# Another order of loads, masks and output weights in a gated cross-attention layer with routed experts on eight cores

## The chip, the cores and the metric

The kernel runs on the 8 NeuronCores of one Trainium2 chip. Each core computes two of the sixteen batches and exchanges nothing with the others. The time is in device microseconds (us) and is that of the slowest core. The engines are PE (TensorE, matmuls), DVE (VectorE), ACT (ScalarE), POOL (GpSimd) and SP, which only issues DMAs here.

## What is computed

One layer: cross-attention with a gate, then a feed-forward part of routed and shared experts with a second gate. All data are float32.

```python
# x, ctx: 16 x 128 x 128; mask: 16 x 1 x 128 x 128; 16 heads of 8
v, k, q = proj(ctx, Wv, bv), proj(ctx, Wk, bk), proj(layernorm(x), Wq, bq)
scores = q @ v^T / sqrt(8); scores = where(mask == 0, -1e9, scores)
a = (softmax(scores) @ k) merged over heads @ Wo.T + bo
x = x + tanh(g_xattn) * a
h = layernorm(x)
w = top 2 of 8 experts by sigmoid(h @ gate.T), grouped, scaled by 2.5
x = x + tanh(g_ffn) * (routed(relu(h @ up)^2 @ down, w) + shared(h))
```

The scores are formed of queries and values, and the probabilities weigh the keys.

## The kernel before

Every instruction is placed by hand: each engine has a list of its own, in the order of the code, and engines meet only at semaphores (`wait_ge`, `then_inc`). The two batches of a core (j = 0 and 1) go through the same steps, interleaved. PSUM has eight banks of 512 float32, called `bank(j, g)` with four for each batch; nearly every bank has several uses one after another, and part of the waits exist only for that.

**Loads.** SP issues `xq_sb` (x, query weights and small vectors, 208 KB), the masks (128 KB), `cv_sb` (context, value and key weights, 256 KB), waits until `cv_sb` is there, and issues `ffn_sb` (output weights, gate, `up`, 576 KB) and `down_sb` (384 KB).

**Start.** PE first runs seven matmuls of zeros (`keep_busy`, L444). Then it transposes x of batch 0 (L448), centres the query weights (L452), spreads the query bias (L455), transposes x of batch 1 and projects the queries of both (L459). DVE takes mean and variance of each transposed x (L692 to L700), POOL raises the variance to the power -1/2 (`inverse_deviation`, L287), and DVE builds the queries (L708). POOL turns the masks into numbers to be added (L283, 0 or a large negative one): batch 0's before the powers and batch 1's behind them.

**First scores.** The sixteen heads are four groups g of four heads i; a group has one bank, in which its four heads stand side by side. `put_mask(j, g)` (L484) opens a bank with the mask, spread over the four heads, as a full-array matmul of 512 columns in bfloat16. `scores(j)` (L498) adds sixteen matmuls on 32 rows each, four groups at a time beside each other. A float32 matmul stands as two records in the trace. DVE takes a maximum per query and head from each bank (L731); these maxima go into free columns of the queries.

**Between the two score blocks** PE projects the keys (`project_keys`, L466) into `bank(1, 1)`, and puts the four masks of batch 1. The mask in that bank waits until ACT has copied the keys (L370).

**Second scores.** PE transposes the queries with the maxima (L479), ACT (batch 0) or DVE (batch 1) spreads them over the heads, PE puts the masks again, now as the transposed matrix (`put_mask_shifted`, L510), and adds the scores less the maximum (L517); `mask_last` (L532) is the mask of the last group. ACT takes the exponentials (L375). Then PE forms the sums of the probabilities with ones (denominators) and with keys (L540).

**Output weights.** `centre_out_weights` (L506, L507) stands on PE behind batch 1's `mask_last` and projects a bias and the centred output weights into `bank(0, 2)`; `out_weights` on DVE (L737, L739) scales both by the gate, POOL adds the bias to x (L303). What follows (residual, output projection, second layer norm, router, experts) is not touched but for the names of tiles.

Of the kernel before, what the change touches and what calls it, by code (L numbers as in the profile page):

```python
# [8 lines left out]
ALU = mybir.AluOpType  # L9
# [29 lines left out]
WARM_UP = 7  # L39
# [9 lines left out]
def columns(parts):  # L49

    at, cols = 0, {}
    for name, n in parts:
# [11 lines left out]
FFN_COLS, FFN_WIDTH = columns((("wo_n", P), ("wo", P), ("gate", EXPERTS), ("gate_b", EXPERTS),  # L64
                               ("before", EXPERTS * EXPERTS), ("pad", 48), ("up", FEATURES)))


def build(nc, xq_w, cv_w, masks, ffn_w, down_w, out):
    ctx = ExitStack()
    with ctx:  # L70
# [9 lines left out]
        ffn_sb = sb("ffn_sb", [P, FFN_WIDTH])  # L80
# [77 lines left out]
        def ffn_c(name):  # L158
            return ffn_sb[:, FFN_COLS[name][0]:FFN_COLS[name][1]]
# [23 lines left out]
        def k_ps(j):  # L183
            return bank(1, 1, j * P, P)
# [4 lines left out]
        def wo_nc_ps():  # L189
            return bank(0, 2, 2 * P, P)  # L190

        def out_bias_ps():
            return bank(0, 2, 3 * P, 1)
# [21 lines left out]
        def routed_ps(j):  # L215
# [3 lines left out]
        s_xq, s_cv, s_masks, s_ffn, s_down = (sem(f"s_{n}_in") for n in ("xq", "cv", "masks", "ffn", "down"))  # L219
# [15 lines left out]
        (s_keys, s_wo_nc_ps, s_wo_nc, s_out_bias, s_x_biased) = (  # L235
            sem(f"s_{n}") for n in ("keys", "wo_nc_ps", "wo_nc", "out_bias", "x_biased"))
# [14 lines left out]
        @block.sync  # L251
        def _(sp):
            sp.dma_start(xq_sb[:, :], xq_w[:, :]).then_inc(s_xq, 16)
            sp.dma_start(mask_in[:, :, :], masks[:, :, :]).then_inc(s_masks, 16)
            sp.dma_start(cv_sb[:, :], cv_w[:, :]).then_inc(s_cv, 16)
            sp.wait_ge(s_cv, 16)
            sp.dma_start(ffn_sb[:, :], ffn_w[:, :]).then_inc(s_ffn, 16)
            sp.dma_start(down_sb[:, :], down_w[:, :]).then_inc(s_down, 16)
            for j in range(LOCAL):
                sp.wait_ge(s_x2, j + 1)  # L260
                sp.dma_start(out[:, j, :], x2[:, j, :]).then_inc(s_out[j], 16)
            for j in range(LOCAL):
                sp.wait_ge(s_out[j], 16)

        @block.gpsimd
        def _(pool):
# [24 lines left out]
            pool.wait_ge(s_masks, 16)  # L291
            mask(0)
            pool.wait_ge(s_power, 1)
            for j in range(LOCAL):
                inverse_deviation(j)
            mask(1)
# [3 lines left out]
            pool.wait_ge(s_ffn, 16)  # L300
            pool.tensor_scalar(wo_scaled[:, :], ffn_c("wo"), tanh_g[:, 0:1], None, ALU.mult).then_inc(s_wo_scaled, 1)
# [32 lines left out]
        def _(act_e):  # L334
# [83 lines left out]
            copy_keys(1)  # L418
            queries_with_max(0)
# [22 lines left out]
        def _(pe):  # L442
            def keep_busy():
                pe.matmul(bank(1, 3), warm[:, :], warm[:, :].unsqueeze(1).to_broadcast([P, IN_GROUP, P]),  # L444
                          start=True, stop=True)
# [36 lines left out]
            def put_mask(j, g):  # L482
                pe.wait_ge(s_mask, j + 1)
                pe.matmul(bank(j, g), ident16[:, :], mask_add[:, j, :].unsqueeze(1).to_broadcast([P, IN_GROUP, P]),  # L484
                          start=True, stop=False)

            def scores(j):
# [3 lines left out]
                for i in range(IN_GROUP):  # L491
                    if i == PAIR:
                        pe.wait_ge(s_q_first[j][1], 1)
                        pe.wait_ge(s_vB, j + 1)
                    v = vA if i < PAIR else vB
                    for g in range(GROUPS):
                        rows = slice(g * QUAD, (g + 1) * QUAD)
                        last = pe.matmul(bank(j, g, i * P, P), q_first[rows, j, i, :], v[rows, j, :], start=False,  # L498
                                         stop=(i == IN_GROUP - 1), tile_position=(g * QUAD, 0))
                        if i == IN_GROUP - 1:  # L500
                            last.then_inc(s_scores, 1)

            def centre_out_weights():
                pe.wait_ge(s_ffn, 16)
                pe.wait_ge(s_probs, 3)
                pe.matmul(out_bias_ps(), ffn_c("wo"), xq_c("bk"), start=True, stop=True)  # L506
                pe.matmul(wo_nc_ps(), ffn_c("wo_n"), neg_centre[:, :], start=True, stop=True).then_inc(s_wo_nc_ps, 1)  # L507
# [52 lines left out]
            def residual(j):  # L560
                pe.wait_ge(s_probs, GROUPS * (j + 1))
                pe.wait_ge(s_x_biased, 1)
                pe.wait_ge(s_wo_nc, 1)
# [10 lines left out]
            def gate_logits(j):  # L574
                pe.wait_ge(s_ncT, j + 1)
                pe.matmul(logits_ps(j), ncT[:, j, :], ffn_c("gate"), start=True, stop=True).then_inc(s_logits, 1)

            def feed_up(j, n):
                pe.wait_ge(s_ncT, j + 1)
                for c in range(*FEATURE_PARTS[n]):  # L580
                    last = pe.matmul(up_ps(j, c, c + 1), ffn_c("up")[:, c * P:(c + 1) * P], ncT[:, j, :],  # L581
# [26 lines left out]
            for _ in range(WARM_UP):  # L608
                keep_busy()
# [19 lines left out]
            transpose_queries(1)  # L629
            scores(0)  # L630
            project_keys()
            put_mask(1, 2)
            pe.wait_ge(s_vB, LOCAL)
            put_mask(1, 0)
            pe.wait_ge(s_keys, LOCAL)
            put_mask(1, 1)
            pe.wait_ge(s_q_first[1][1], 1)
            put_mask(1, 3)
# [14 lines left out]
            centre_out_weights()  # L653
# [35 lines left out]
        def _(dve):  # L689
# [43 lines left out]
            def out_weights():  # L733

                dve.wait_ge(s_wo_nc_ps, 1)
                dve.wait_ge(s_bos, 1)
                dve.tensor_scalar(out_bias[:, :], out_bias_ps(), tanh_g[:, 0:1], bo_scaled[:, :], ALU.mult, ALU.add)\  # L737
                    .then_inc(s_out_bias, 1)
                dve.tensor_scalar(wo_nc[:, :], wo_nc_ps(), tanh_g[:, 0:1], None, ALU.mult).then_inc(s_wo_nc, 1)  # L739

# [31 lines left out]
            def bias_choices(j):  # L772
# [3 lines left out]
                                  ffn_c("gate_b").rearrange(halves, n=2), ALU.add).then_inc(s_router[j], 1)  # L776
# [29 lines left out]
            def break_ties(j):  # L806

                before = ffn_c("before").rearrange("p (e o) -> p e o", e=EXPERTS)
# [51 lines left out]
            out_weights()  # L860
# [127 lines left out]
```

## Time and profile before

| | us |
|---|---|
| median of 3 runs (lowest to highest) | 37.45 (37.32 to 37.47) |
| the profiled execution | 37.44 |
| its span on the slowest core (3) | 35.7 |
| spans of all cores | 34.8 to 35.7 |
| busy on the slowest core: PE, DVE, ACT, POOL | 30.3, 20.7, 15.8, 9.6 |

The span goes from the first to the last instruction of a core; the 1.7 us beside it lie outside. All times below are from the profile of this one execution, and on core 3 if no other is named. The profile page gives the totals, the timeline every instruction with its start and duration. The duration of a matmul includes a fixed latency after its last column; the time that it costs PE in a row of matmuls is the distance to the next one's start.

### The profile page before, as it was taken

How to read it: one execution, taken by the hardware profiler on the slowest of the kernel's cores; microseconds unless marked ns; L12 is line 12 of the kernel's file. 1: busy time of each engine (PE TensorE's matmuls, PEld its weight loads, DVE VectorE, ACT ScalarE, POOL GpSimd, SP SyncE). 2: the span in 40 equal slices, each digit the busy share in tenths (PEclk: the TensorE clock that was granted, in tenths of full speed). 3: DMA queues.
4: the chain of work that ended last, by engine and by line, in shares of the span. 5: the costliest groups of instructions: out<-in, count | busy, mean ns of one | idle time of the engine just before them, and what ended most of it. 6: DMA issues, size and time to landing. Idle time of an engine off the chain costs nothing.

```text
span 35.7 us, 909 instructions; the slowest of 8 cores (34.8 to 35.7 us)
## 1 busy us (share of the span) xinstructions
PE 30.3 (85%) x344; PEld 21.9 (61%) x344; DVE 20.7 (58%) x71; ACT 15.8 (44%) x41; POOL 9.6 (27%) x30
## 2 busy tenths in 40 slices
PE   0899999994998999999999999999999935889100
PEld 0333789370981773753758996679999915669000
DVE  0830077648369959937102697553599899865300
ACT  1951132019914009379519910050769899440000
POOL 3830905880006000000000810027018224306100
PEclk9999999999999999999999999999999999999999
DMA  0089902078962000000000000000000000000220
GB/s 0 2 204 220 156 5 92 0 144 294 360 217 86 0 18 0 0 0 0 0 0 0 0 18 0 0 0 0 0 0 9 0 0 0 0 0 18 73 67 6
DMA packets 1012, 1.78 MB, mean 50 GB/s; under 512 B 112, under 2 KB 624, under 8 KB 1008
## 3 DMA queue, kind: packets, MB, share of 16 engines
q1 hardware_dynamic: 1008, 1.72, 18.5%
q8 instruction: 3, 0.05, 0.6%
q14 instruction: 1, 0.01, 0.1%
HBM read 1.59 MB, written 0.13 MB: 48 GB/s over the span
## 4 chain that ended last, share of the span: by engine, by line
PE 76%; ACT 9%; issue 4%; DVE 3%; DVEq 0%
PE ps L540 11%; PE ps L444 9%; PE ps L517 8%; PE ps L581 7%; PE ps L498 6%; PE ps L484 5%; PE ps L602 3%; PE ps L594 3%; PE ps L459 3%; ACT relu L394 2%; PE ps L565 2%; PE ps L466 2%; PE ps L510 2%; PE ps L571 2%; PE ps L532 2%
## 5 line engine op out<-in xcount | busy, mean ns | idle before, releaser
L731 DVE TENSOR_REDUCE q_sb<-ps 128x4 f32<-128x512 f32 x8 | 5.0, 682 | 1.3 <-PE ps L498 1.3
L375 ACT ACTIVATE probsT<-ps 128x512 f32<-128x512 f32 x8 | 4.1, 602 | 2.0 <-PE ps L517 2.0
L444 PE MATMUL ps<-warm 128*128 128x512 bf16 x7 | 3.2, 630 | 1.0 <-DVE warm L843 1.0
L581 PE MATMUL ps<-ncT,ffn_sb 128*128 128x128 f32 x24 | 3.5, 282 | 0.0
L602 PE MATMUL ps<-down_sb,act_w 128*128 128x128 f32 x16 | 2.5, 290 | 1.1 <-DVE act_w L833 0.9
L303 POOL TENSOR_SCALAR x_biased<-xq_sb,out_bias 128x256 f32<-128x256 f32 x1 | 0.9, 932 | 8.4 <-DVE out_bias L737 8.4
L581 PEld LDWEIGHTS ps<-ncT,ffn_sb 128*128 128x128 f32 x24 | 3.0, 193 | 0.0
L602 PEld LDWEIGHTS ps<-down_sb,act_w 128*128 128x128 f32 x16 | 2.0, 190 | 1.4 <-DVE act_w L833 1.4
L484 PE MATMUL ps<-mask_add,ident 128*128 128x512 bf16 x8 | 2.6, 438 | 0.1
L540 PE MATMUL ps<-probsT,keys 128*32 128x128 f32 x64 | 2.5, 276 | 0.0
L307 POOL TENSOR_TENSOR rstd<-var_eps,power 128x1 f32<-128x1 f32 x2 | 1.1, 560 | 4.9 <-DVE var_eps L761 4.9
L444 PEld LDWEIGHTS ps<-warm 128*128 128x128 bf16 x7 | 0.9, 140 | 2.4 <-issue 1.4
L540 PE MATMUL ps<-probsT,ones 128*32 128x128 f32 x64 | 2.3, 276 | 0.0
L394 ACT ACTIVATE relu<-ps 128x256 f32<-128x256 f32 (+1 forms) x4 | 2.0, 488 | 0.7 <-PE ps L581 0.6
L744 DVE RECIPROCAL inv_den<-ps 128x128 f32<-128x128 f32 x2 | 1.9, 958 | 0.5 <-PE ps L540 0.5
L692 DVE BATCH_NORM_STATS2 stat<-ps 128x6 f32<-128x128 f32 x2 | 0.6, 299 | 2.7 <-PE ps L448 2.7
L400 ACT ACTIVATE act<-relu 128x256 f32<-128x256 f32 (+1 forms) x4 | 2.1, 520 | 0.1
L361 ACT ACTIVATE q_top<-ps,xq_sb 128x128 f32<-128x128 f32 x4 | 1.1, 368 | 2.2 <-PE ps L479 2.2
L517 PE MATMUL ps<-q_top,vA 32*128 32x256 f32 x16 | 1.9, 426 | 0.1
L540 PEld LDWEIGHTS ps<-probsT,ones 128*32 128x32 f32 x64 | 1.6, 109 | 0.5 <-issue 0.4
L498 PE MATMUL ps<-vA,q_first 32*128 32x128 f32 x32 | 1.5, 296 | 0.5 <-ACT vA L346 0.5
L498 PEld LDWEIGHTS ps<-vA,q_first 32*128 32x128 f32 x32 | 1.1, 185 | 1.2 <-ACT vA L346 0.9
(108 smaller groups left out, 64.3 us busy)
## 6 DMA issues: line engine op xcount, KB each, us to landing
ffn_sb<-ffn_w SPq DMA_DIRECT2D x1, 576.0 KB, 4.2
down_sb<-down_w SPq DMA_DIRECT2D x1, 384.0 KB, 5.0
cv_sb<-cv_w SPq DMA_DIRECT2D x1, 256.0 KB, 4.7
xq_sb<-xq_w SPq DMA_DIRECT2D x1, 208.0 KB, 2.7
mask_in<-masks SPq DMA_DIRECT2D x1, 128.0 KB, 2.4
out<-x SPq DMA_DIRECT2D x2, 64.0 KB, 1.6
```

Source lines behind the costliest of these rows:

```text
L375: act_e.activation(probsT[:, j, g, :, :].rearrange("p i q -> p (i q)"), bank(j, g), ACT.Exp).then_inc(s_probs, 1)
L394: act_e.activation(relu[:, j, a:b, :].rearrange("p c t -> p (c t)"), up_ps(j, a, b), ACT.Relu, scale=-1.0)\
L400: act_e.activation(act[:, j, a:b, :].rearrange("p c t -> p (c t)"), relu[:, j, a:b, :].rearrange("p c t -> p (c t)"), ACT.Square).then_inc ...
L444: pe.matmul(bank(1, 3), warm[:, :], warm[:, :].unsqueeze(1).to_broadcast([P, IN_GROUP, P]), start=True, stop=True)
L484: pe.matmul(bank(j, g), ident16[:, :], mask_add[:, j, :].unsqueeze(1).to_broadcast([P, IN_GROUP, P]), start=True, stop=False)
L498: last = pe.matmul(bank(j, g, i * P, P), q_first[rows, j, i, :], v[rows, j, :], start=False, stop=(i == IN_GROUP - 1), tile_position=(g * ...
L517: done = pe.matmul(bank(j, g, n * PAIR * P, PAIR * P), (vA, vB)[n][rows, j, :], q_top[rows, j, n * PAIR:(n + 1) * PAIR, :], start=(n == 0 ...
L540: done = pe.matmul(ps[i * QUAD:(i + 1) * QUAD, place:place + P], of(g, i), probsT[:, j, g, i, :], start=first, stop=last, tile_position=(0 ...
L581: last = pe.matmul(up_ps(j, c, c + 1), ffn_c("up")[:, c * P:(c + 1) * P], ncT[:, j, :], start=True, stop=True)
L602: last = pe.matmul(routed_ps(j), act_w[:, j, c, :], down_sb[:, c * P:(c + 1) * P], start=(c == 0), stop=(c == ROUTED_CHUNKS - 1))
L731: dve.tensor_reduce(tops, bank(j, g).rearrange("p (n i k) -> p n i k", n=2, k=P), AX.X, ALU.max).then_inc(s_max, 1)
L744: dve.reciprocal(inv_den[:, j, :], bank(j, 1, 0, P)).then_inc(s_inv, 1)
```

## The change

**Loads.** `cv_sb` is issued second and the masks third. `ffn_sb` is split: `out_sb` (output weights, gate, tie table, 192 KB) is issued fourth, without a wait, and `up_sb` (384 KB) and `down_sb` behind the wait for `cv_sb`.

**Start.** Five matmuls of zeros in place of seven. Both transposes of x come first. The four masks of batch 0 no longer stand there; two `keep_busy` matmuls do, one before and one behind the wait for the bias. POOL takes the powers first and batch 0's mask behind them.

**Masks behind the scores.** For batch 0 the scores open the banks and the masks are added and close them, so that it is now the four masks that release DVE's maxima.

**Output weights early.** Their two projections come behind those of the keys, ahead of batch 1's scores; all of these now go to `bank(0, 0)` and wait for batch 0's first maximum, and for the load of `out_sb`. ACT and no longer DVE scales them, behind its copies of the keys and ahead of its work on batch 0's queries. The third shifted mask of batch 0 waits for the copies of the keys and for the scaled output weights, since it takes their bank.

The core of the diff:

```diff
-WARM_UP = 7
+WARM_UP = 5
         def k_ps(j):
-            return bank(1, 1, j * P, P)
+            return bank(0, 0, j * P, P)
...
             sp.dma_start(xq_sb[:, :], xq_w[:, :]).then_inc(s_xq, 16)
+            sp.dma_start(cv_sb[:, :], cv_w[:, :]).then_inc(s_cv, 16)
             sp.dma_start(mask_in[:, :, :], masks[:, :, :]).then_inc(s_masks, 16)
-            sp.dma_start(cv_sb[:, :], cv_w[:, :]).then_inc(s_cv, 16)
+            sp.dma_start(out_sb[:, :], out_w[:, :]).then_inc(s_wo, 16)
             sp.wait_ge(s_cv, 16)
-            sp.dma_start(ffn_sb[:, :], ffn_w[:, :]).then_inc(s_ffn, 16)
+            sp.dma_start(up_sb[:, :], up_w[:, :]).then_inc(s_up_in, 16)
...
+            def out_weights():
+
+                act_e.wait_ge(s_k_ps, 1)
+                act_e.wait_ge(s_bos, 1)
+                act_e.activation(out_bias[:, :], out_bias_ps(), ACT.Identity, bias=bo_scaled[:, :], scale=tanh_g[:, 0:1])\
+                    .then_inc(s_out_bias, 1)
+                act_e.activation(wo_nc[:, :], wo_nc_ps(), ACT.Copy, scale=tanh_g[:, 0:1]).then_inc(s_wo_nc, 1)
...
-            def project_keys():
+            def project_keys_and_centre_out_weights():
+                pe.wait_ge(s_max, 1)
                 for j in range(LOCAL):
-                    last = pe.matmul(k_ps(j), cv_c("ctx")[:, j * P:(j + 1) * P], cv_c("wk"), start=True, stop=True)
-                last.then_inc(s_k_ps, 1)
+                    pe.matmul(k_ps(j), cv_c("ctx")[:, j * P:(j + 1) * P], cv_c("wk"), start=True, stop=True)
+                pe.wait_ge(s_wo, 16)
+                pe.matmul(out_bias_ps(), out_c("wo"), xq_c("bk"), start=True, stop=True)
+                pe.matmul(wo_nc_ps(), out_c("wo_n"), neg_centre[:, :], start=True, stop=True).then_inc(s_k_ps, 1)
...
             transpose_x(0)
+            transpose_x(1)
             centre_query_weights()
             query_bias()
-            transpose_x(1)
             project_queries(0)
             project_queries(1)
-            pe.wait_ge(s_ident16, 1)
-            put_mask(0, 1)
+            keep_busy((0, 1))
             pe.wait_ge(s_bq, 1)
-            put_mask(0, 2)
-            pe.wait_ge(s_stat, 1)
-            put_mask(0, 0)
-            pe.wait_ge(s_stat, 2)
-            put_mask(0, 3)
+            keep_busy((0, 1))
             transpose_queries(0)
...
             transpose_with_max(0)
-            for g in range(GROUPS - 1):
-                put_mask_shifted(0, g)
+            put_mask_shifted(0, 1)
+            put_mask_shifted(0, 2)
+            pe.wait_ge(s_keys, LOCAL)
+            pe.wait_ge(s_wo_nc, 1)
+            put_mask_shifted(0, 0)
             shifted_scores(0)
```

What this moves on the engines is shown at four places. In these rows `ps` is PSUM, `warm` the zeros, `ident` an identity (the bfloat16 one with masks), and x2 a count of instructions.

PE from the start to the first scores, before:

```order
L444 MATMUL ps<-warm 128x512 x7
L448 MATMUL ps<-ident,xq_sb 128x128
L452 MATMUL ps<-xq_sb,neg_centre 128x128
L455 MATMUL ps<-ident,xq_sb 128x128
L448 MATMUL ps<-ident,xq_sb 128x128
L459 MATMUL ps<-wq_c,xq_sb 128x128 x2
L484 MATMUL ps<-mask_add,ident 128x512 x4
L471 MATMUL ps<-ident,q_sb 128x128
L473 MATMUL ps<-ident,q_sb 128x128
L462 MATMUL ps<-cv_sb 128x256
L471 MATMUL ps<-ident,q_sb 128x128
```

PE from the start to the first scores, now:

```order
L455 MATMUL ps<-warm 128x512 x5
L459 MATMUL ps<-ident,xq_sb 128x128 x2
L463 MATMUL ps<-xq_sb,neg_centre 128x128
L466 MATMUL ps<-ident,xq_sb 128x128
L470 MATMUL ps<-wq_c,xq_sb 128x128 x2
L455 MATMUL ps<-warm 128x512 x2
L485 MATMUL ps<-ident,q_sb 128x128
L487 MATMUL ps<-ident,q_sb 128x128
L473 MATMUL ps<-cv_sb 128x256
L485 MATMUL ps<-ident,q_sb 128x128
```

Two of the seven zero matmuls have gone, two new ones and no masks stand between the projections and the transposes of the queries, and the second transpose of x has moved ahead.

PE from batch 0's scores to batch 0's shifted masks, before:

```order
L498 MATMUL ps<-vA,q_first 128x128 x8
L498 MATMUL ps<-vB,q_first 128x128 x8
L466 MATMUL ps<-cv_sb 128x128 x2
L484 MATMUL ps<-mask_add,ident 128x512 x4
L498 MATMUL ps<-vA,q_first 128x128 x8
L498 MATMUL ps<-vB,q_first 128x128 x8
L479 MATMUL ps<-ident,q_sb 128x128 x2
```

The same place now:

```order
L514 MATMUL ps<-vA,q_first 128x128 x8
L514 MATMUL ps<-vB,q_first 128x128 x8
L498 MATMUL ps<-mask_add,ident 128x512 x8
L478 MATMUL ps<-cv_sb 128x128 x2
L480 MATMUL ps<-xq_sb,out_sb 128x1
L481 MATMUL ps<-neg_centre,out_sb 128x128
L514 MATMUL ps<-vA,q_first 128x128 x8
L514 MATMUL ps<-vB,q_first 128x128 x8
L493 MATMUL ps<-ident,q_sb 128x128 x2
```

All eight masks stand between the two score blocks, and the two projections of the output weights have come in behind those of the keys.

PE from batch 1's shifted scores on, before:

```order
L517 MATMUL ps<-q_top,vA 128x256 x4
L517 MATMUL ps<-q_top,vB 128x256 x4
L532 MATMUL ps<-ident,mask_add 128x512
L506 MATMUL ps<-xq_sb,ffn_sb 128x1
L507 MATMUL ps<-neg_centre,ffn_sb 128x128
L540 MATMUL ps<-probsT,ones 32x128 x12
```

The same place now:

```order
L528 MATMUL ps<-q_top,vA 128x256 x4
L528 MATMUL ps<-q_top,vB 128x256 x4
L543 MATMUL ps<-ident,mask_add 128x512
L551 MATMUL ps<-probsT,ones 32x128 x12
L551 MATMUL ps<-probsT,keys 32x128 x12
```

The last mask is followed at once by the sums with ones.

SP's loads, as one piece of the difference (the widths are in 4-byte columns):

```order
-L253 DMA xq_sb<-xq_w 128x416
-L254 DMA mask_in<-masks 128x256
+L252 UNCONDITIONAL_BRANCH
+L254 DMA xq_sb<-xq_w 128x416
 L255 DMA cv_sb<-cv_w 128x512
-L257 DMA ffn_sb<-ffn_w 128x1152
-L258 DMA down_sb<-down_w 128x768
-L261 DMA out<-x 128x128 x2
+L256 DMA mask_in<-masks 128x256
+L257 DMA out_sb<-out_w 128x384
+L259 DMA up_sb<-up_w 128x768
+L260 DMA down_sb<-down_w 128x768
```

The masks and the context have changed places, and one load has become two with the wait between them.

## Rows read from the trace of the kernel before

**Rows 1.** The page: granted clock by slice of a fortieth; share of the waits' chain
```profile
PEclk9999999999999999999999999999999999999999
...
PE 76%; ACT 9%; issue 4%; DVE 3%; DVEq 0%
```

**Rows 2.** Spans of the cores: us from first to last instruction, mean granted clock
```profile
core 0: 34.8 us, clock 1.000
...
core 3: 35.7 us, clock 1.000
```

**Rows 3.** Timeline, core 3, start: start us, us, engine, line, operation, tiles
```profile
1.04 3.17 PE L444 MATMUL ps<-warm 128*128 128x512 bf16 x7 [1.04 <-DVE warm L843]
...
3.47 0.20 ACT L411 ACTIVATE tanh_g<-xq_sb 128x2 f32<-128x2 f32 x1 [1.19 <-DMA xq_sb<-xq_w]
...
3.81 0.67 POOL L283 TENSOR_SCALAR mask_add<-mask_in 128x128 bf16<-128x128 int32 x1
...
4.46 0.30 DVE L692 BATCH_NORM_STATS2 stat<-ps 128x6 f32<-128x128 f32 x1 [2.34 <-PE ps L448]
...
4.88 0.28 ACT L337 ACTIVATE wq_c<-ps 128x128 f32<-128x128 f32 x1 [1.21 <-PE ps L452]
...
6.23 1.44 PE L484 MATMUL ps<-mask_add,ident 128*128 128x512 bf16 x4
...
6.44 0.33 SPq L257 DMA_DIRECT2D ffn_sb<-ffn_w  x1
...
7.50 0.27 PE L471 MATMUL ps<-ident,q_sb 128*128 128x128 f32 x1
...
7.92 0.63 ACT L354 ACTIVATE q_first<-ps,xq_sb 128x128 f32<-128x128 f32 x2 [2.33 <-PE ps L473]
...
8.95 0.39 PE L498 MATMUL ps<-vA,q_first 32*128 32x128 f32 x4 [0.52 <-ACT vA L346]
```

**Rows 4.** Timeline of core 0, PE: the first masks and scores
```profile
5.76 1.03 PE L484 MATMUL ps<-mask_add,ident 128*128 128x512 bf16 x4
...
8.07 0.73 PE L498 MATMUL ps<-vA,q_first 32*128 32x128 f32 x16 [0.52 <-ACT vA L346]
```

**Rows 5.** Timeline of core 4, ACT: the first use of xq
```profile
3.77 0.20 ACT L411 ACTIVATE tanh_g<-xq_sb 128x2 f32<-128x2 f32 x1 [1.49 <-DMA xq_sb<-xq_w]
```

**Rows 6.** Timeline of core 3, the middle, between the two score blocks
```profile
10.05 0.71 PE L466 MATMUL ps<-cv_sb 128*128 128x128 f32 x4
10.14 2.48 DVE L731 TENSOR_REDUCE q_sb<-ps 128x4 f32<-128x512 f32 x4 [0.92 <-PE ps L498]
...
10.60 1.31 PE L484 MATMUL ps<-mask_add,ident 128*128 128x512 bf16 x4
...
10.80 0.45 ACT L370 ACTIVATE keys<-ps 128x128 f32<-128x128 f32 x2 [0.86 <-PE ps L466]
11.30 0.17 PEld L484 LDWEIGHTS ps<-mask_add,ident 128*128 128x128 bf16 x2 [0.60 <-ACT keys L370]
...
11.84 0.73 PE L498 MATMUL ps<-vA,q_first 32*128 32x128 f32 x16
...
12.94 0.44 PE L479 MATMUL ps<-ident,q_sb 128*128 128x128 f32 x2
...
13.22 0.81 PE L510 MATMUL ps<-ident,mask_add 128*128 128x512 bf16 x3
```

**Rows 7.** Timeline of core 3, the end of the middle
```profile
18.51 0.39 PE L532 MATMUL ps<-ident,mask_add 128*128 128x512 bf16 x1
...
18.59 2.06 ACT L375 ACTIVATE probsT<-ps 128x512 f32<-128x512 f32 x4 [1.17 <-PE ps L517]
...
19.27 0.86 PE L540 MATMUL ps<-probsT,ones 128*32 128x128 f32 x24
...
20.50 0.89 PEld L540 LDWEIGHTS ps<-probsT,ones 128*32 128x32 f32 x32
```

**Rows 8.** DMA issues: tile, queue, count, KB each, median us to landing
```profile
cv_sb<-cv_w SPq DMA_DIRECT2D x1, 256.0 KB, 4.7
```

More of the change, by code:

```diff
@@ L63, with build @@
 CV_COLS, CV_WIDTH = columns((("ctx", LOCAL * P), ("wv", P), ("wk", P)))
-FFN_COLS, FFN_WIDTH = columns((("wo_n", P), ("wo", P), ("gate", EXPERTS), ("gate_b", EXPERTS),
-                               ("before", EXPERTS * EXPERTS), ("pad", 48), ("up", FEATURES)))
-def build(nc, xq_w, cv_w, masks, ffn_w, down_w, out):
+OUT_COLS, OUT_WIDTH = columns((("wo_n", P), ("wo", P), ("gate", EXPERTS), ("gate_b", EXPERTS),
+                               ("before", EXPERTS * EXPERTS), ("pad", 48)))
+def build(nc, xq_w, cv_w, masks, out_w, up_w, down_w, out):
     ctx = ExitStack()
@@ L189, in wo_nc_ps @@
         def wo_nc_ps():
-            return bank(0, 2, 2 * P, P)
+            return bank(0, 0, 2 * P, P)
         def out_bias_ps():
-            return bank(0, 2, 3 * P, 1)
+            return bank(0, 0, 3 * P, 1)
         def x1_ps(j):
@@ L216, in routed_ps @@
             return bank(j, 3, 0, P)
-        s_xq, s_cv, s_masks, s_ffn, s_down = (sem(f"s_{n}_in") for n in ("xq", "cv", "masks", "ffn", "down"))
+        s_xq, s_cv, s_masks, s_wo, s_up_in, s_down = (sem(f"s_{n}_in") for n in ("xq", "cv", "masks", "wo", "up", "down"))
         s_out = [sem(f"s_out{j}") for j in range(LOCAL)]
@@ L234, in build @@
             sem(f"s_{n}") for n in ("scores", "max", "q_top_ps", "shifted", "probs"))
-        (s_keys, s_wo_nc_ps, s_wo_nc, s_out_bias, s_x_biased) = (
-            sem(f"s_{n}") for n in ("keys", "wo_nc_ps", "wo_nc", "out_bias", "x_biased"))
+        (s_keys, s_wo_nc, s_out_bias, s_x_biased) = (
+            sem(f"s_{n}") for n in ("keys", "wo_nc", "out_bias", "x_biased"))
         (s_den, s_sums, s_inv, s_attnT, s_x1_ps, s_ncT_ps, s_x1, s_ncT, s_logits) = (
@@ L295, in _ @@
                 inverse_deviation(j)
+            pool.wait_ge(s_masks, 16)
+            mask(0)
             mask(1)
@@ L418, in _ @@
             copy_keys(1)
+            out_weights()
             queries_with_max(0)
@@ L442, in _, with keep_busy @@
         def _(pe):
-            def keep_busy():
-                pe.matmul(bank(1, 3), warm[:, :], warm[:, :].unsqueeze(1).to_broadcast([P, IN_GROUP, P]),
+            def keep_busy(b):
+                pe.matmul(bank(*b), warm[:, :], warm[:, :].unsqueeze(1).to_broadcast([P, IN_GROUP, P]),
                           start=True, stop=True)
@@ L483, in put_mask @@
                 pe.wait_ge(s_mask, j + 1)
-                pe.matmul(bank(j, g), ident16[:, :], mask_add[:, j, :].unsqueeze(1).to_broadcast([P, IN_GROUP, P]),
-                          start=True, stop=False)
+                done = pe.matmul(bank(j, g), ident16[:, :], mask_add[:, j, :].unsqueeze(1).to_broadcast([P, IN_GROUP, P]),
+                                 start=(j > 0), stop=(j == 0))
+                if j == 0:
+                    done.then_inc(s_scores, 1)
             def scores(j):
@@ L497, in scores @@
                         rows = slice(g * QUAD, (g + 1) * QUAD)
-                        last = pe.matmul(bank(j, g, i * P, P), q_first[rows, j, i, :], v[rows, j, :], start=False,
-                                         stop=(i == IN_GROUP - 1), tile_position=(g * QUAD, 0))
-                        if i == IN_GROUP - 1:
+                        last = pe.matmul(bank(j, g, i * P, P), q_first[rows, j, i, :], v[rows, j, :],
+                                         start=(j == 0 and i == 0), stop=(j > 0 and i == IN_GROUP - 1),
+                                         tile_position=(g * QUAD, 0))
+                        if j > 0 and i == IN_GROUP - 1:
                             last.then_inc(s_scores, 1)
[L503 to L507, printed above, removed]
             def put_mask_shifted(j, g):
@@ L859, in _ @@
             queries_with_max(1)
-            out_weights()
             invert(0)
@@ L980 @@
         in_maps.append({n: np.ascontiguousarray(arrays[n])
-                        for n in ("xq_w", "cv_w", "masks", "ffn_w", "down_w")})
+                        for n in ("xq_w", "cv_w", "masks", "out_w", "up_w", "down_w")})
     nc = bacc.Bacc("TRN2", target_bir_lowering=False, num_devices=1)
```

50 lines of the change are left out of this document (23 added, 27 removed).

## The prediction, made before the changed kernel was run

> **What bounds the kernel now.** Read first the spans of the cores and the line of the granted clock. The time is that of the slowest core: core 3 spans 35.7 us, core 0 only 34.8 [rows 2], with the same instructions. The clock column shows full speed in every slice [rows 1], but the durations say otherwise: a warm-up matmul of 512 columns takes 0.43 us (seven begin every 0.43, 3.17 in all [rows 3]), which is 1.2 GHz, while a mask of the same 512 columns later takes 0.216 (three of L510 in 0.81, that is 0.38 for one and 0.216 for each further one [rows 6]), which is 2.4 GHz. So the clock rises somewhere on the way, and on each core at another time: on core 0 before its first masks (four in 1.03, that is 0.38 and three times 0.216 [rows 4]), on core 3 within them (four in 1.44 [rows 3]). That is why core 3 begins its score matmuls at 8.95 [rows 3] and core 0 at 8.07 [rows 4]: 0.88 of the 0.9 between their spans. From there on all cores run the same way, so the slowest is the one whose start is the slowest.
>
> Next comes the chain of waits: PE 76% of it [rows 1]. In the start it goes through data arriving (ACT sees xq at 3.47, on core 4 at 3.77 [rows 3, 5]), but PE is in its warm-up matmuls until 4.2 and its first transpose is finished only for DVE at 4.46; then come ACT's copy of the centred query weights (4.88), the projections, four masks from 6.23 to 7.50, the transposes of the queries at 7.50, and from 7.92 ACT, which splits them by heads and makes vA [rows 3]. The first scores start 1.03 after that. In the middle, PE works through, but for one stall, between the scores of batch 0 (end 10.05) and those of batch 1 (start 11.84) [rows 6], and PE, not DVE, is late: DVE's four maxima take 2.48 from 10.14 and end at 12.62, and PE comes to the transposes that need them only at 12.94, after batch 1's scores [rows 6]. So whatever PE does between the two score blocks is paid in full. Later PE has hardly a gap.
>
> **The change, part by part.** All sums start from the profiled execution: span 35.7, time 37.44, against a median of 37.45, so the two can be used as one.
>
> Start of PE. Two warm-ups less: at 0.43 each PE is free at 3.14 and not at 4.0. It cannot use all of that, since xq is seen at 3.47 [rows 3]. With 0.1 for PE to see it and another 0.1 for a weight load that nothing hides, the first transpose ends at about 3.9 in the array and not at 4.21; the second transpose now follows at once (0.21) and the centring (0.43) ends at 4.52, where it ended at 4.64. So on this core the centred weights, the projection and what follows come 0.12 earlier: PE is through the projections at 6.11 for 6.23. Then stood four masks, two at 0.43 and two at 0.216, up to 7.50; now two filler matmuls, 0.86 at the low clock, up to 6.97. The queries of DVE do not hold this back: statistics start at about 4.1 for 4.46, so POOL's power is through 0.3 earlier and the first queries are ready by 6.5. Sum for core 3: 0.53 earlier, if its clock rises at the same moment as before. Core 4 gets its xq 0.3 later [rows 5] and gains 0.2 to 0.3. Bounds: at most the two warm-ups, 0.86; at least 0.1, for a core whose xq is late and whose clock rises late. I take 0.35: between 0.53 (the clock as before) and 0.18, because PE now stands still from 3.14 to 3.57 just ahead of the stretch in which the clock rose on core 0, and a core that misses its rise there does the two transposes of the queries (0.11 each at the high clock, twice that at the low) and part of the fillers slowly. **-0.35**.
>
> Loads. cv goes second, masks third, the output weights (192 KB) fourth; up and down follow when cv has landed. In the trace cv as the third load takes 4.7 us from its issue [rows 8], and SP, which waits for it, goes on at 6.44 [rows 3]; as the second it can hardly be later, and PE needs it only at 7. The masks, if they inherit the third place's 6.4, are converted by POOL at 0.67 each [rows 3] by 7.8, and PE wants the first at 9.7. Free, with 1.9 us of cover for the first. wo lands behind them, needed at about 11.9. Costed at nothing; a mask later than 9.7 would be paid one for one. SP's wait for cv holds up only up and down, whose tiles are used only by the experts, at the very end.
>
> Between the scores. Before: from 10.05 to 11.84, 1.79 in all, made of 0.55 for the keys, four masks, and a stall in which PE waits for ACT's copies of the keys (its weight load had been idle 0.60 when it came at 11.30 [rows 6]). Now: eight masks, the first 0.23 and seven at 0.216, 1.74; the two key projections, four passes of 0.111 (L466: four in 0.71 with a first load of 0.1 and the last one's 0.16 of latency), 0.44; the two projections of the output weights with the change to row tiles behind them, 0.54, which is what stands between 18.73, where the last mask's 0.216 is over, and 19.27 [rows 7]. Sum 2.72. The stall is gone, four masks and the output weights have come in: **+0.93**. DVE starts its maxima 0.3 later, behind the first mask (its end is 0.38 after its start, and a little), ends at 2.9 after the scores, and PE asks at 3.8: hidden. The key projections overwrite bank 0 and wait for the first maximum, at 1.1 after the scores, where PE comes at 1.74: hidden. ACT now does the copies of the keys (0.45 [rows 6]) and out_weights behind them (some 0.5, by a 128x128 activation of 0.28 [rows 3]) from 2.8 to 3.75, and is free before it is given the transposes at 4.3. The wait in front of the third shifted mask ends at 3.8 and PE arrives there at 4.5: hidden; queued behind it are all shifted scores.
>
> The end of the middle. The output weights no longer stand behind the second batch's last mask: from that mask's start at 18.51 to the sums at 19.27 are 0.76 [rows 7], and it will be 0.31, the mask's 0.216 and 0.1 for a first load that nothing hides: **-0.45**. What is late next? The exponentials end at 20.65 (18.59 and 2.06), and of the second batch's sums of ones, which begin at 20.50 and take 0.22 a group, the fourth group needs the last [rows 7]: 21.16 less 0.45 is 20.71. It just fits; were it not, 0.05. DVE loses two small operations that nothing waits for, POOL's x_biased comes long before it is wanted.
>
> Sum: 37.44 - 0.35 + 0.93 - 0.45 = 37.57.
>
> A rule that speaks against the change: the weight loads of masks run beside the matmul before them, as the pitch of 0.216 shows [rows 6]. The Trainium skill (TensorE: Matmul & The Clock Gate, Part 3, The mechanism) says that a weight load overlaps matmuls in flight only where the row group differs. By that rule each of the eight full-array masks would show its load of about 0.1, 0.8 in all, and the time would be 38.4; the trace does not bear it out, and it gets 1 in 100 within the last rival below.
>
> **The rivals.** (1) The start gives all of its 0.53 and a little more: xq is early on the slowest core and the clock rises as before. 37.3 to 37.45. For it: core 3 has its xq at 3.47 [rows 3] and would gain the 0.53. Against: the slowest of eight decides, and the late ones differ from run to run. (2) Faster than before beyond the bound: the front would have to give 0.7 or more, near the whole 0.86; 37.1. Against it stands xq at 3.47. (3) Slower: the pause of PE ahead of the transposes delays the rise of the clock on the slowest core, beyond the point where the fillers (0.86 slow, 0.43 fast) and the query transposes are run. It happens in the stretch 3.1 to 7.5; its price is 0.2 for the transposes, and up to 0.2 where the value projection too (0.43 fast) shows; it decides once the rise comes later than about 7.3. The start then gives 0.15 and the time is 37.44 - 0.15 + 0.48 = 37.77. For it: core 3 shows that a rise at 7.05 occurs with PE busy throughout. (4) The change does not do what it says: masks, wo or ACT's longer queue arrive after PE, or loads show; each tenth is paid, 38 and more. Against: the covers above.
>
> **How the numbers follow.** Forecast, 37.45 to 37.7: 0.48. Rival 1: 0.15. Rival 2: 0.08. Rival 3, 37.7 to 37.9: 0.24. Rival 4: 0.05. A measurement of this kernel tells 0.5% from no change, that is 37.26 and 37.64. Faster: rival 2, 0.08. Same: rival 1 and three quarters of the forecast, 0.51. Slower: the rest of the forecast and rivals 3 and 4, 0.41. The range 37.3 to 37.9 leaves out rival 2, rival 4 and a little of rival 3.
>
> **What would show it.** In the changed profile: PE's first transpose at about 3.7 and DVE's statistics at 4.1; the first scores on the slowest core at 8.6, by 0.35 earlier (rival 3: 8.8); from the last scores of batch 0 to the first of batch 1 2.7 us, with eight masks at 0.216 and no wait; ACT's out_weights done before the transposes reach it; from the second batch's last mask to the sums 0.31; from the first scores to the end the 35.7 - 8.95 = 26.8 of before plus 0.48, 27.25. The forecast is wrong if that last number differs by over 0.1 (the middle is misread) or if the slowest core's first scores lie outside 8.4 to 8.85 (the start is).

## The result, and the profile after

| us | before | changed |
|---|---|---|
| median of 6 runs each | 37.39 | 38.88 |
| lowest to highest | 37.0 to 37.69 | 38.67 to 39.62 |
| the profiled execution | 37.44 | 39.62 |
| its span on the slowest core | 35.7 (core 3) | 37.6 (core 2) |

The ratio is 1.0404 (95% interval 1.0343 to 1.0464): 4% slower, where 37.57 was forecast, and outside the range of 37.3 to 37.9. The profiled execution is the longest of the six; in the other five the longest core spans 36.8 to 37.0. The ratios leave out executions that the comparison takes for disturbed, and for some kernels here these are executions with a late clock, so spans of single executions stand beside them.

Where [rows 2] had cores between 34.8 and 35.7, the spans now fall into two groups. The view of the cores' spans, changed kernel:

```profile
core 0: 35.3 us, clock 1.000
...
core 2: 37.6 us, clock 1.000
...
core 5: 36.8 us, clock 1.000
core 6: 35.0 us, clock 1.000
```

Cores 0, 4 and 6 take 35.0 to 35.3 and the five others 36.8 to 37.6. The page's two lines that answer to [rows 1], the granted clock by slice and the chain of waits:

```profile
PEclk9999999999999999999999999999999999999999
...
PE 71%; DMA 9%; ACT 6%; issue 4%; DVE 2%; DVEq 0%
```

The clock column still says full speed everywhere, and as before the durations must be asked. New in the chain is DMA with 9%: the chain now goes through the arrival of xq, which seven warm-ups had covered.

The timeline of core 6, PE in the start (start, duration, engine, line, operation, tiles; in brackets the idle time before and what ended it):

```profile
3.61 0.66 PE L459 MATMUL ps<-ident,xq_sb 128*128 128x128 f32 x2 [0.25 <-DMA xq_sb<-xq_w]
...
5.06 0.79 PE L470 MATMUL ps<-wq_c,xq_sb 128*128 128x128 f32 x4
5.69 0.59 PE L455 MATMUL ps<-warm 128*128 128x512 bf16 x2
...
6.49 0.60 PE L473 MATMUL ps<-cv_sb 128*128 128x256 f32 x2
...
7.76 0.73 PE L514 MATMUL ps<-vA,q_first 32*128 32x128 f32 x16 [0.57 <-ACT vA L348]
```

And core 2, the slowest:

```profile
1.87 1.49 PE L455 MATMUL ps<-warm 128*128 128x512 bf16 x3
4.35 0.66 PE L459 MATMUL ps<-ident,xq_sb 128*128 128x128 f32 x2 [1.00 <-DMA xq_sb<-xq_w]
...
5.81 1.22 PE L470 MATMUL ps<-wq_c,xq_sb 128*128 128x128 f32 x4
6.82 1.06 PE L455 MATMUL ps<-warm 128*128 128x512 bf16 x2
...
8.10 1.06 PE L473 MATMUL ps<-cv_sb 128*128 128x256 f32 x2
...
9.76 1.15 PE L514 MATMUL ps<-vA,q_first 32*128 32x128 f32 x16 [0.38 <-issue]
```

The same instructions take 0.79 or 1.22, 0.59 or 1.06, 0.60 or 1.06, 0.73 or 1.15: the first number of each pair is the high clock or nearly so, the second the low one. On core 6 the clock rises within the projections, on core 2 only after the first scores have begun. The bracket of core 2's first transpose shows what is different ahead of it: PE stood still for 1 us, waiting for xq. (The bracket counts from the end of the last zeros with their latency, 3.36; counted from 3.14, where the next matmul could have begun, the stop is 1.21. Below, a stop is counted from there.) The trace also holds a record of the granted clock. It begins only with full clock, and the page's column counts the time ahead of it, which has no record, as full speed. It begins at these times, beside the first transpose and the first scores of the same core:

| core | first transpose | full clock from | first scores | span |
|---|---|---|---|---|
| 0, 4, 6 | 3.66, 3.60, 3.61 | 6.2, 5.7, 5.3 | 8.08, 7.97, 7.76 | 35.3, 35.2, 35.0 |
| 5 | 3.71 | 10.0 | 9.11 | 36.8 |
| 7 | 4.07 | 9.8 | 9.47 | 36.9 |
| 1 | 4.24 | 8.9 | 9.64 | 36.9 |
| 3 | 4.23 | 10.5 | 9.63 | 37.4 |
| 2 | 4.35 | 10.7 | 9.76 | 37.6 |
| before, all eight | 4.00 | 4.0 to 7.05 | 8.0 to 8.95 | 34.8 to 35.7 |

The middle, core 6, the place of [rows 6]:

```profile
8.87 1.90 PE L498 MATMUL ps<-mask_add,ident 128*128 128x512 bf16 x8
9.30 2.48 DVE L743 TENSOR_REDUCE q_sb<-ps 128x4 f32<-128x512 f32 x4 [1.31 <-PE ps L498]
...
10.61 0.61 PE L478 MATMUL ps<-cv_sb 128*128 128x128 f32 x4
...
11.05 0.28 PE L480 MATMUL ps<-xq_sb,out_sb 128*128 128x1 f32 x2
...
11.59 0.73 PE L514 MATMUL ps<-vA,q_first 32*128 32x128 f32 x16
11.70 0.45 ACT L372 ACTIVATE keys<-ps 128x128 f32<-128x128 f32 x2 [2.98 <-PE ps L481]
...
12.27 0.38 ACT L381 ACTIVATE wo_nc<-ps,tanh_g 128x128 f32<-128x128 f32 x1
...
12.97 0.81 PE L521 MATMUL ps<-ident,mask_add 128*128 128x512 bf16 x3
13.17 0.63 ACT L363 ACTIVATE q_top<-ps,xq_sb 128x128 f32<-128x128 f32 x2 [0.53 <-PE ps L493]
```

From the first mask to batch 1's scores 2.72 (8.87 to 11.59): eight masks 1.74, the keys 0.44, the output weights 0.54, the three terms of the prediction to the hundredth. ACT is done with `wo_nc` at 12.65 and gets the transposes at 13.17; nothing on PE waits. DVE begins 0.43 behind the first mask's start and is through before PE asks. On core 2 the same stretch begins at the low clock:

```profile
11.28 1.90 PE L498 MATMUL ps<-mask_add,ident 128*128 128x512 bf16 x8
...
14.00 0.73 PE L514 MATMUL ps<-vA,q_first 32*128 32x128 f32 x16
```

The masks themselves are fast there too, but the sixteen scores ahead of them stretch to 1.52 (9.76 to 11.28) where core 6 needs 1.11 (7.76 to 8.87).

The end of the middle, core 6, the place of [rows 7]:

```profile
18.26 0.39 PE L543 MATMUL ps<-ident,mask_add 128*128 128x512 bf16 x1
...
18.58 0.86 PE L551 MATMUL ps<-probsT,ones 128*32 128x128 f32 x24
```

0.32 from the last mask to the sums, against 0.76 before and 0.31 forecast. The DMA part of the page, in answer to [rows 8]:

```profile
cv_sb<-cv_w SPq DMA_DIRECT2D x1, 256.0 KB, 3.5
...
mask_in<-masks SPq DMA_DIRECT2D x1, 128.0 KB, 4.7
```

The masks have inherited the third place's 4.7 us and hold up nobody.

So against the forecast the profiled execution lost 2.05 (39.62 less 37.57), on core 2: first scores 9.76 for 8.60, 1.16; from first scores to second 4.24 for 3.82, 0.42; from there to the end 23.6 for 23.42, 0.18; outside the span 2.02 for 1.74, 0.28. The first two are the clock and xq. Of the third, cores 0 and 4 to 7 show 23.42 to 23.45, so it is no cost of the new order. This was the longest of the six executions. The median lies 1.31 over the forecast: the longest core has 36.8 to 37.0 in the other five, 1.0 to 1.2 over the 35.8 that the forecast holds, and 1.87 to 2.08 lie outside it for 1.74.

### The profile page after: what moved, and what is told of

It reads as the page before. It is cut to its first block, busy times and chain, and to the rows that moved or that the text cites. A ratio compares the mean times of both kernels' runs of the same rounds, so it can differ in the third digit from the quotient of the medians.

```text
span 37.6 us, 908 instructions; the slowest of 8 cores (35.0 to 37.6 us)
## 1 busy us (share of the span) xinstructions
PE 31.3 (83%) x344; PEld 22.7 (60%) x344; DVE 20.1 (53%) x69; ACT 16.3 (43%) x43; POOL 9.5 (25%) x30
## 4 chain that ended last, share of the span: by engine, by line
PE 71%; DMA 9%; ACT 6%; issue 4%; DVE 2%; DVEq 0%
PE ps L551 11%; DMA xq_sb<-xq_w 9%; PE ps L528 7%; PE ps L514 7%; PE ps L593 7%; PE ps L498 5%; PE ps L614 3%; PE ps L470 3%; PE ps L606 3%; ACT relu L404 2%; PE ps L473 2%; PE ps L455 2%; PE ps L575 2%; PE ps L459 2%; PE ps L521 2%
## 5 line engine op out<-in xcount | busy, mean ns | idle before, releaser
L593 PE MATMUL ps<-ncT,up_sb 128*128 128x128 f32 x24 | 3.5, 282 | 0.0
L593 PEld LDWEIGHTS ps<-ncT,up_sb 128*128 128x128 f32 x24 | 3.0, 193 | 0.0
L726 DVE TENSOR_TENSOR q_first<-ps,xq_sb 128x256 f32<-128x256 f32 x3 | 1.2, 420 | 1.4 <-PE ps L487 0.8
```

The source lines that it names most:

```text
L593: last = pe.matmul(up_ps(j, c, c + 1), up_sb[:, c * P:(c + 1) * P], ncT[:, j, :], start=True, stop=True)
```

## The experiments

Each diff is against the kernel named. Only the profiled executions show starts and the clock. Of the others only the cores' spans are known, and there a "late core" is one with over 36.3 us of span. The theory was that PE's stop between the warm-ups and the transposes makes the clock rise late; the rivals, that the number of zeros or the order of the loads does it, or that the middle costs more than counted.

**Seven warm-ups, the rest as changed.**

```diff
-WARM_UP = 5
+WARM_UP = 7
```

> The changed kernel with seven matmuls of zeros ahead of the first transpose instead of five. Theory of the clock (PE standing still from 3.1 until xq is seen lets the clock rise 3.4 us later on some cores): no core rises later than about 7.5, first scores on the slowest core at 8.6 to 9.0, time 37.7 to 38.0, the 0.48 of the middle being all that is left. Rival of the middle (masks and output weights between the scores cost more than 0.48): stays at 38.8 to 39.0.

Measured: 37.85 (37.7 to 37.92), ratio 1.0143 (1.009 to 1.0195) to before. In four executions no core spans over 36.0. PE, core 5, the slowest of the profiled one:

```profile
4.00 0.63 PE L459 MATMUL ps<-ident,xq_sb 128*128 128x128 f32 x2
...
5.43 1.22 PE L470 MATMUL ps<-wq_c,xq_sb 128*128 128x128 f32 x4
6.44 0.76 PE L455 MATMUL ps<-warm 128*128 128x512 bf16 x2
...
8.53 0.73 PE L514 MATMUL ps<-vA,q_first 32*128 32x128 f32 x16 [0.56 <-ACT vA L348]
```

The late rises are gone; in the profiled execution full clock comes at 6.8 at the latest: two warm-ups more, which take 0.86 by themselves, give back 1.03 of the median. What remains over before, which had 37.31 in the executions beside these, is 0.54. The longest core is 35.8 to 36.0, where before has 35.3 to 35.7 beside them: the middle's +0.48, less a little for the start. The other 0.2 lies outside the span, 1.86 to 1.94 for 1.67 to 1.76.

**Before with five warm-ups**, run twice, at different times.

```diff
-WARM_UP = 7
+WARM_UP = 5
```

> The kernel before with five matmuls of zeros, nothing else. Theory of the clock: some cores rise as late as 10, first scores on the slowest core at 9.4 to 9.8, time 38.0 to 38.5. Rival of the middle: PE is free earlier and nothing is lost, 37.2 to 37.4.

> The kernel before with five matmuls of zeros, once more, since its time lay 2.2 to 2.95 above its longest core where all others have 1.7 to 2.1. If that was those executions: times 1.7 above the longest core, 36.8 to 38.9, by how many cores rise late. If it belongs to the kernel: above 2.1 again.

Measured: 38.96 (38.08 to 39.55), ratio 1.0284 (1.017 to 1.0398), and 39.14 (38.72 to 39.69), ratio 1.0458 (1.0373 to 1.0543). That edit alone costs about as much as the whole change, though not in the same places. Its slowest profiled cores began to transpose at 4.33 and 4.05, had full clock only from 9.9 and 9.3, and their first scores at 10.3 and 10.0; in the other run core 0 did the same (4.15, 9.4, 10.13). But only five of the eight executions have a late core at all, and those without one still took 38.1 to 38.7, since here 2.2 to 3.0 us lie outside the span for 1.7 of before. Of the 1.7 that the eight executions lie over before in the mean, about 0.8 is within the longest core and 0.95 outside it, and the first ratio rests on the two executions without a late core. The time outside came back in the second run, so it belongs to this kernel; its cause stays open. What this run shows of the stop is therefore its late cores, and not its time.

**Context second, masks third, in the kernel before.**

```diff
-sp.dma_start(mask_in[:, :, :], masks[:, :, :]).then_inc(s_masks, 16)
 sp.dma_start(cv_sb[:, :], cv_w[:, :]).then_inc(s_cv, 16)
+sp.dma_start(mask_in[:, :, :], masks[:, :, :]).then_inc(s_masks, 16)
```

> The kernel before with the context load second and the masks third. If the larger load behind xq delays xq: xq is seen at 3.5 to 4.2 and not at 3.3 to 3.9 by the cores, most of it hidden under seven matmuls of zeros, 37.4 to 37.6. If the order of loads does nothing to xq: 37.3 to 37.5 with xq at 3.3 to 3.9. Masks later than 6 would show in front of the first four masks of PE, which stand at 5.8 to 6.2: up to 0.9 more, 38.3.

Measured: 37.77 (37.5 to 37.87), ratio 1.0114 (1.0053 to 1.0176). No late clock. The first mask of batch 0 stands at 6.0 to 6.4 on all cores where it stood at 5.4 to 6.2, as the masks now land late (cores 0 to 2 wait 0.2 to 0.4 for POOL's mask there), and all cores end at 35.5 to 35.8. So in the old order of PE, which wants masks ahead of the queries, the new order of loads costs 0.4; the changed kernel hides it by putting them behind the scores.

**The old order of loads in the changed kernel.**

```diff
-sp.dma_start(cv_sb[:, :], cv_w[:, :]).then_inc(s_cv, 16)
 sp.dma_start(mask_in[:, :, :], masks[:, :, :]).then_inc(s_masks, 16)
+sp.dma_start(cv_sb[:, :], cv_w[:, :]).then_inc(s_cv, 16)
```

> The changed kernel with masks second and context third, five matmuls of zeros. If the late xq is what decides the clock: pause of PE shorter by 0.3, fewer cores rise late, 38.2 to 38.6. If five matmuls alone decide it: 38.7 to 38.9, as the changed kernel.

Measured: 38.61 (38.53 to 39.12), ratio 1.0348 (1.027 to 1.0425), two to four late cores in each execution. The late rise stays with the masks in second place, so the order of loads is not its cause. The median is 0.27 below that of the changed kernel, with fewer late cores; whether that is the order or chance isn't shown. Whether the order moves the arrival of xq isn't shown: ACT first uses it at 3.3 to 3.9 before, 3.5 to 4.2 in the changed kernel, 3.2 to 3.8 here, but 3.1 to 4.0 with seven warm-ups and the changed order.

**Stop, then two more zeros**, in the changed kernel.

```diff
 pe.wait_ge(s_xq, 16)
+keep_busy((1, 3))
+keep_busy((1, 3))
 transpose_x(0)
```

> The changed kernel with five matmuls of zeros, then the wait for xq, then two more ahead of the first transpose. So PE does seven, as before the change, but still stands still from 3.1 until xq is seen. The transposes come 0.86 later than in the changed kernel, so that either way at least 0.5 is added to the start of the fast cores. If the pause decides the clock: some cores still rise between 8 and 10.5 and the time is 39.0 to 39.7. If the number of matmuls decides it: all rise by 7.5, first scores at 8.9 to 9.3, 38.1 to 38.5.

Measured: 39.55 (38.76 to 39.63), against 37.32 for before. The zeros are seven again. Three executions have two to four cores at 36.9 to 37.6. The fourth has five at 36.4 to 36.8; the two zeros behind the stop make every start later, and whether their clock was late can't be told from spans. Core 2 of the profiled one:

```profile
1.87 1.49 PE L455 MATMUL ps<-warm 128*128 128x512 bf16 x3
4.04 1.01 PE L455 MATMUL ps<-warm 128*128 128x512 bf16 x2 [0.68 <-DMA xq_sb<-xq_w]
...
6.27 1.22 PE L470 MATMUL ps<-wq_c,xq_sb 128*128 128x128 f32 x4
...
8.13 0.42 PE L485 MATMUL ps<-ident,q_sb 128*128 128x128 f32 x1
```

At 8.13 this core is still slow; full clock comes at 9.75, though PE has worked without a gap since 4.04. Cores 0 and 1 of the same execution got xq at the same moment. First core 0, then core 1:

```profile
4.86 0.63 PE L459 MATMUL ps<-ident,xq_sb 128*128 128x128 f32 x2
...
7.29 1.06 PE L455 MATMUL ps<-warm 128*128 128x512 bf16 x2
...
10.23 0.73 PE L514 MATMUL ps<-vA,q_first 32*128 32x128 f32 x16 [0.38 <-issue]
```

```profile
4.86 0.63 PE L459 MATMUL ps<-ident,xq_sb 128*128 128x128 f32 x2
...
6.68 0.59 PE L455 MATMUL ps<-warm 128*128 128x512 bf16 x2
...
8.90 0.73 PE L514 MATMUL ps<-vA,q_first 32*128 32x128 f32 x16 [0.57 <-ACT vA L348]
```

Both stopped for 0.91 and began to transpose at 4.86, but core 0 has full clock from 9.7 and spans 37.5, core 1 from 5.5 and spans 36.2. So the late rise by itself is worth 1.2 us of span here, and the stop allows it without forcing it. Seven zeros without a stop and seven with one differ by 1.7 us in the median. Part of that is only that two zeros stand behind the arrival of xq, which begins the transposes up to 0.86 later; but on the late cores the clock comes 3 us after the latest with seven in a row (6.8). So it is the stop that lets the clock rise late, not the number of zeros.

**Six warm-ups, and nine**, in the changed kernel (the same line as above).

> The changed kernel with six matmuls of zeros: PE stands still from 3.57 until xq is seen (3.5 to 4.2), half a microsecond at most. If the length of the pause decides: only cores with the latest xq rise late, in some executions none; the time lies between those of seven and five, 37.8 to 38.8, and spreads. If any pause does it: 38.7 to 38.9.

> The changed kernel with nine matmuls of zeros: no pause on any core, the transposes at 4.9 at the earliest and so 0.85 later than with seven where the clock has not risen, less where it has. 37.9 to 38.5 and no late rise. If PE did not limit the start with seven: 37.8 as with seven.

Six measured 37.51, 37.67, 38.94 and 38.97. In the two short executions the longest core is 35.6 and 35.7, in the two long ones core 7 alone has 36.9 and 37.0. The ratio of the short two is 1.0081 (1.0001 to 1.0161). So with a shorter stop the late core is rarer and not cheaper; the profiled execution is a short one, and that the clock made the other two long is inferred from their spans. Nine measured 38.32 (38.18 to 38.49), ratio 1.0277 (1.0216 to 1.0339): seven cores begin to transpose at 4.86, their first scores stand at 8.8 to 9.2 where the late cores of the kernel with a stop, with transposes at 4.7 to 4.9, had 10.1 to 10.2. Full clock comes at the latest at 6.9, and the cores span 35.6 to 36.5. No core of the profiled execution is late by its clock; the two zeros more than seven take 0.86 and cost 0.47 of the median.

**Masks of batch 0 behind the scores and the new start, nothing else**, in the kernel before (seven warm-ups, old loads, output weights in their old place).

```diff
-            pe.wait_ge(s_ident16, 1)
-            put_mask(0, 1)
+            keep_busy((0, 1))
...
             scores(0)
+            pe.wait_ge(s_ident16, 1)
+            for g in range(GROUPS):
+                put_mask(0, g)
```

> The kernel before with the new start of PE at seven matmuls of zeros and the masks of batch 0 behind its scores, nothing else: loads, keys and output weights as before. From the first scores of batch 0 to those of batch 1 2.89 + 0.86 = 3.75, from there to the end 23.87. The start of the slowest core 0.4 earlier if moving its slow masks away helps it, not at all if not: 37.8 or 38.2.

Measured: 37.93 (37.62 to 39.43), ratio 1.0142 (1.0081 to 1.0202); first to second scores 3.66, from there to the end 23.88 as before. So four masks moved between the score blocks cost 0.77 there and bring back about 0.4 in the start. In the longest execution one core, with seven warm-ups, got xq very late:

```profile
4.68 0.66 PE L448 MATMUL ps<-ident,xq_sb 128*128 128x128 f32 x2 [0.47 <-DMA xq_sb<-xq_w]
...
6.13 1.22 PE L459 MATMUL ps<-wq_c,xq_sb 128*128 128x128 f32 x4
...
10.08 0.83 PE L500 MATMUL ps<-vA,q_first 32*128 32x128 f32 x16 [0.38 <-issue]
```

It stood still for 0.68 behind its zeros (0.47 in the bracket) and had full clock from 10.3. A stop can do it with seven zeros too, when it comes by chance; but core 2 beside it, which began at 4.48, had full clock from 4.65.

**Output weights early**, with what belongs to it: their load apart and fourth, ACT in place of DVE for the scaling, and batch 1's mask that waits for the keys last of its four. Start, loads of masks and context, and batch 0's masks ahead of the scores are as before.

```diff
             put_mask(1, 1)
+            centre_out_weights()
             scores(1)
...
             put_mask_shifted(0, 1)
             put_mask_shifted(0, 2)
+            pe.wait_ge(s_wo_nc, 1)
             put_mask_shifted(0, 0)
```

> The kernel before with its own start, loads and masks, but with the output weights loaded apart (fourth) and projected ahead of the scores of batch 1, and the mask that waits for the keys put last of the four. Output weights 0.54 in, 0.45 out, 0.2 of the stall filled: from scores to scores 3.2, from there to the end 23.43, 37.2 to 37.3. If the output weights cost more than their own time there: 37.5 and more.

Measured: 37.28 (37.12 to 37.48), ratio 0.9998 (0.9948 to 1.0048). First to second scores 3.12 (0.23 more than 2.89: part of the 0.54 fell into PE's wait for the keys), from there to the end 23.43 for 23.87 (0.44 less). The net gain of 0.2 within the span is not seen in the time, since some 0.15 more lies outside it.

**Keys into PE's wait**, in the kernel before. The key projections need only the context, and PE waits 0.5 for ACT's vA ahead of batch 0's scores [rows 3].

```diff
+            pe.wait_ge(s_q_first[0][0], 1)
+            project_keys()
             scores(0)
-            project_keys()
```

(The mask that waits for the keys' copy moves to the end of its four.)

> The kernel before with its key projections ahead of the scores of batch 0 and the mask that waits for the keys last, output weights and loads as before. Scores of batch 0 0.1 later, scores of batch 1 about 0.9 earlier, but DVE's maxima then hold the transposes back: from scores of batch 0 to the end 0.3 less, 37.0 to 37.2. If DVE did not hold them back: 36.6.

Measured: 37.12 (36.66 to 37.32), ratio 0.9912 (0.9826 to 0.9998), at the edge of the noise. Score to score 2.08 for 2.89; but PE now reaches the transposes ahead of DVE:

```profile
12.53 0.44 PE L479 MATMUL ps<-ident,q_sb 128*128 128x128 f32 x2 [0.48 <-DVE q_sb L732]
```

Of the 0.81, 0.55 is given back behind the second scores (24.42 to the end for 23.87), most of it in this wait for the maxima. That leaves a free place of 0.5 ahead of the wait, and the projections of the output weights are 0.54.

**Both: keys and output weights early.** The e7 kernel, "output weights early", with the keys moved as in the last diff.

> As the run with the output weights early, and the key projections ahead of the scores of batch 0, where PE waits 0.5 for ACT. If that wait covers them but for about 0.1: scores to scores 2.55, DVE's maxima of batch 0 then end just when PE is through batch 1's scores, 36.6 to 36.8. If the keys push the scores of batch 0 back by their full 0.55: 37.1 to 37.3.

Measured: **36.93 (36.61 to 36.98, 6 runs), ratio 0.9882 (0.9837 to 0.9927)**, the fastest here and below both kernels: 1.2% less than before, small but clear of the noise. It is 0.1 to 0.3 more than was expected. Core 2:

```profile
8.42 0.71 PE L477 MATMUL ps<-cv_sb 128*128 128x128 f32 x4
...
9.06 0.73 PE L515 MATMUL ps<-vA,q_first 32*128 32x128 f32 x16
...
11.09 0.35 PE L483 MATMUL ps<-xq_sb,out_sb 128*128 128x1 f32 x2
...
11.70 0.73 PE L515 MATMUL ps<-vA,q_first 32*128 32x128 f32 x16
...
12.81 0.44 PE L496 MATMUL ps<-ident,q_sb 128*128 128x128 f32 x2
```

2.64 from score to score with the output weights inside (2.55 was expected), no wait ahead of the transposes, and 23.41 to 23.46 to the end; 1.71 to 1.98 lie outside the span. It keeps seven warm-ups and PE's old start.

## Why the prediction was wrong, point by point

**Between the scores, +0.93: right.** 3.82 or 3.83 from first to second scores on every core that has full clock there, 3.82 forecast.

**Output weights gone from the end, -0.45: right.** 23.43 for 23.87. The exponentials did not become the bound.

**First scores to end, 27.25: right** on cores 0, 4 and 6 (core 6: 35.0 less 7.76 is 27.24); the five others have 27.28 to 27.85, most of it from scores at the low clock.

**Loads, ACT, the new waits, at nothing: right** within the span. Rival 4 did not come about. Not foreseen was time outside the span: the changed kernel has 1.87 to 2.08 there, all kernels with the split load 1.71 to 2.08, and the kernel before 1.67 to 1.76. The split adds one input to the program, but it can't be the whole cause: "keys into PE's wait" has the old loads and still shows 1.76 to 2.02. The cause stays open.

**The rule on weight loads: not borne out.** Eight full-array masks took 1.74 on core 6, 0.217 each, with loads between them. The Trainium skill (TensorE: Matmul & The Clock Gate, Part 3, The mechanism) lets a load run beside a matmul only where the row group differs; by it these eight would have taken some 2.5, an estimate from the 0.1 that a load takes here. The 38.4 that this rule gave came near the measured time by chance: the lost time is not in the masks.

**The start, -0.35: this is the step that failed.** The prediction let PE stand still until xq, priced the stop at two slow query transposes and part of the fillers, and so took 8.6 for the first scores of the slowest core. They came at 9.76, and at 9.1 to 9.6 on four more. Two things were wrong in it. First the size of what the stop does to the clock: core 5 had xq as assumed (first transpose 3.71) and still reached its first scores at 9.11, because full clock came at 10.0. Beside core 6, which began 0.1 earlier and had full clock from 5.3, that is 1.35 us, and a further 0.4 in the scores. Second, xq was taken at core 3's 3.47 with 0.3 for a late core; with seven warm-ups everything up to 4.0 was covered, with five each core pays its own xq, here up to 4.24. So core 5 lost 0.92 up to the second scores by its clock alone (9.11 for 8.60, and 4.23 for 3.82 behind it). Core 2 lost 1.58 (1.16 and 0.42); its xq came 0.64 later than core 5's, which is the rest. Seven warm-ups, with no stop on most cores, take away 1.03 of the 1.31 that the median lies over the forecast.

**Rival 3 had the mechanism and the wrong price.** It named the stop, the place and the later rise, and gave 37.77: 0.2 for the transposes and up to 0.2 for the value projection. Its assumption was that the rise moves a little beyond 7.3. In fact it moved beyond the start of the first scores on four cores of eight (9.8 to 10.7) and to 8.9 on a fifth, and everything from the projections to the transposes of the queries ran slow. With 0.24 it also had too small a chance: in each of the six executions three to five cores were late, and the slowest of eight decides. Its evidence, that a rise at 7.05 occurs with PE busy throughout, came from a PE that had not stopped, and so could not size what a stop does.

## What to carry to other kernels

Warm-up matmuls cover the variation of the first load as well as waiting for the clock: count them against the late arrivals over cores and executions, not against one profile. Nor is more always better: nine were never late but 0.47 us slower than seven. Don't let PE stop between them and the first real work; a shorter warm-up that opens a gap of half a microsecond can move the clock's rise by several microseconds on some cores, and in a run on eight cores one is enough. To find the clock, compare durations of equal instructions, and to find a gain, put work that is ready early into a wait that the critical engine already has.

## What the runs showed that was not expected

- All fourteen profiled cores with full clock only from 8.9 to 10.7 us had stopped for 0.6 to 1.2 us behind their first zeros, and PE busy without a gap for 5.7 us behind the stop did not prevent it (the kernel with a stop and two more zeros: 4.04 to 9.75). No profiled core without a stop has its record of full clock begin later than 7.1. Not every stop does it: cores 0, 4 and 6 of the changed kernel stopped for 0.45 to 0.5 and rose at 5.3 to 6.2, and cores 0 and 1 of the kernel with a stop and two more zeros stopped equally long and rose at 9.7 and 5.5. So the length of the stop alone does not tell the two apart; what does is open.
- The page's clock line shows full speed in slices in which every matmul takes twice its later time.
- The kernel before with five warm-ups had 2.2 to 3.0 us outside its span in all eight executions. All other executions have 1.67 to 2.08, the changed kernel with its five warm-ups included, but for one of the kernel before (40.84 in all), which has 2.34.
- Not tried: the changed kernel with its stop filled by small work that ends the moment xq arrives, and the changed order of loads in the fastest kernel.
